# Node rows four chunks ahead of edge rows in the attention stage of a two-layer graph kernel, and the first loads of the final scatter inside it

## The diff under test

Node stages get a lead of their own, `AHEAD = 4` chunks more than before; node and edge items no longer share slots and signals: the edge chunk has its own slot for statistics (`EDGE = 2`), its own two slots for normalized rows (`e_normed`) and its own signals (`e_y`, `e_stats`, `e_aggr`, `e_log`, `e_rstd`, `e_done`, `e_out`), and the nodes go by a numbering of two items a chunk. In the last `EARLY = 4` steps of attention SP also issues, behind its store of the edge chunk, the load of one chunk for the final scatter (chunks 0 to 3). The order of the stages on each engine stays as it was, apart from the place of these loads. The diff, cut to its core:

```diff
+AHEAD = 4
+EARLY = 4
+        e_normed = part([2, TPC, D])
-        NORM = [("dense", NN), ("dst", NC), ("attend", 3 * NC)]
+        NORM = [("dense", NN), ("dst", NC), ("attend", NN)]
-        x_out = signal("x_out", 4, 16, [("dense", NN), ("attend", 3 * NC)])
+        x_out = signal("x_out", 4, 16, NODES)
+        e_done, e_out = signal("e_done", 1, 1, ATT), signal("e_out", 2, 16, ATT)
...
+            def att_store(c):
+                sp.wait_ge(e_done.of(c), e_done.after(c))
+                sp.dma_start(sorted_rows(attended, c), e_normed[:, c.slot(2), :, :]).then_inc(e_out.of(c), 16)
...
-            run(sp, "attend", [(3, flag_load), (2, node_load(0)), (2, node_load(1)), (0, att_store(0)),
-                               (0, att_store(1)), (0, att_store(2))], NC)
-            x_out.end(sp, "attend")
...
-            run(sp, "rest", [(0, rest_load)], NC)
+            def early_rest(c):
+                if isinstance(c.j, int) and c.index() >= NC - EARLY:
+                    one = At("rest", 0, c.index() - (NC - EARLY))
+                    f_turned.end(sp, "attend")
+                    done = At("attend", 0, one.u)
+                    sp.wait_ge(e_out.of(done), e_out.after(done))
+                    rest_load(one)
+            def later_rest(c):
+                if not isinstance(c.j, int) or c.index() >= EARLY:
+                    rest_load(c)
+            run(sp, "attend", [(3, flag_load), (AHEAD + 2, node_load(0)), (AHEAD + 2, node_load(1)), (0, att_store),
+                               (AHEAD, node_store(0)), (AHEAD, node_store(1)), (0, early_rest)], NC)
+            e_out.end(sp, "attend")
+            run(sp, "rest", [(U, later_rest)], NC)
...
-            run(pe, "attend", [(0, att_y), (2, att_turn(1)), (1, node_turn(0)), (2, att_turn(2)), (1, node_turn(1)),
-                                (0, node_y(0)), (2, att_qkv), (0, node_y(1)), (3, att_turn(0)), (2, att_logit)], NC)
+            run(pe, "attend", [(0, att_y), (2, att_turn(1)), (AHEAD + 1, node_turn(0)), (2, att_turn(2)),
+                               (AHEAD + 1, node_turn(1)), (AHEAD, node_y(0)), (2, att_qkv), (AHEAD, node_y(1)),
+                               (3, att_turn(0)), (2, att_logit)], NC)
...
-            run(act, "attend", [(2, att_keep(1)), (1, node_keep(0)), (2, att_keep(2)), (1, node_keep(1)), (0, root(0)),
-                                (1, att_exp), (0, root(1)), (0, node_norm(0)), (2, att_k), (1, att_reciprocal),
-                                (2, att_v), (3, att_keep(0)), (0, root(2)), (0, node_norm(1))], NC)
+            run(act, "attend", [(2, att_keep(1)), (AHEAD + 1, node_keep(0)), (2, att_keep(2)), (AHEAD + 1, node_keep(1)),
+                                (0, edge_root), (1, att_exp), (AHEAD, node_root(0)), (AHEAD, node_norm(0)), (2, att_k),
+                                (1, att_reciprocal), (2, att_v), (3, att_keep(0)), (AHEAD, node_root(1)),
+                                (AHEAD, node_norm(1))], NC)
...
+            def edge_norm(c):
+                rows = by_tile(bank[7][:, :])
+                dve.wait_ge(e_rstd.of(c), e_rstd.after(c))
+                dve.wait_ge(e_out.of(c), e_out.free(c))
+                for t in range(TPC):
+                    last = dve.tensor_scalar(e_normed[:, c.slot(2), t, :], rows[:, t, :], mv[:, EDGE, t, 0:1],
+                                             rstd[:, EDGE, t:t + 1], ALU.subtract, ALU.mult)
+                last.then_inc(e_done.of(c), 1)
...
-            run(dve, "attend", [(1, att_max), (0, att_measure(0)), (0, att_measure(1)), (0, att_norm),
-                                (0, node_shift(0)), (1, att_sums), (2, att_qk), (1, att_agg), (0, att_measure(2)),
-                                (0, node_shift(1))], NC)
+            run(dve, "attend", [(1, att_max), (0, edge_measure), (AHEAD, node_measure(0)), (0, edge_norm),
+                                (AHEAD, node_shift(0)), (1, att_sums), (2, att_qk), (1, att_agg),
+                                (AHEAD, node_measure(1)), (AHEAD, node_shift(1))], NC)
```

More of the change, by code:

```diff
@@ L431, in gnn_kernel @@
         a_agg = signal("a_agg", 2, 1, ATT)
-        def norm_slot(c):
-            return c.slot(3 if c.phase == "attend" else 2)
+        EDGE = 2
         def norm_rows(c):
-            return by_tile(bank[6 if c.u % 3 else 7][:, :]) if c.phase == "attend" else res[:, norm_slot(c), :, :]
+            return by_tile(bank[6][:, :]) if c.phase == "attend" else res[:, c.slot(2), :, :]
         def normed_by(c):
[L443 to L451, removed]
+            return n_node if c.phase == "attend" else n_done
         def wait_norm_slot(eng, c):
-            sig, what, ago = normed_by(c)
-            eng.wait_ge(sig.of(what), sig.after(what, ago))
+            sig = normed_by(c)
+            eng.wait_ge(sig.of(c), sig.after(c, 2))
         def turn_bank(c):
@@ L602, in node_load, with node_store @@
                 return f
-            def att_store(i):
+            def att_store(c):
+                sp.wait_ge(e_done.of(c), e_done.after(c))
+                sp.dma_start(sorted_rows(attended, c), e_normed[:, c.slot(2), :, :]).then_inc(e_out.of(c), 16)
+            def node_store(half):
                 def f(c):
[L606 to L611, removed]
-                return f
-            run(sp, "attend", [(3, flag_load), (2, node_load(0)), (2, node_load(1)), (0, att_store(0)),
-                               (0, att_store(1)), (0, att_store(2))], NC)
-            x_out.end(sp, "attend")
+                    node = c.item(2, half)
+                    if node.last:
+                        x_out.earlier(sp, node, NN)
+                    sp.wait_ge(n_node.of(node), n_node.after(node))
+                    sp.dma_start(file_rows(out, N, node), normed[:, node.slot(4), :, :]).then_inc(x_out.of(node), 16)
+                return f
             def rest_load(c):
@@ L1334, in measure @@
             def measure(c):
-                s, rows = norm_slot(c), norm_rows(c)
+                s, rows = c.slot(2), norm_rows(c)
                 for t in range(TPC):
@@ L1346, in norm @@
             def norm(c):
-                s, (sig, what, _) = norm_slot(c), normed_by(c)
+                s = c.slot(2)
                 dve.wait_ge(n_rstd.of(c), n_rstd.after(c))
@@ L1491, in att_agg, with edge_measure @@
             def att_agg(c):
-                s, item = c.slot(2), c.item(3, 0)
+                s = c.slot(2)
                 dve.wait_ge(a_rden.of(c), a_rden.after(c))
                 dve.wait_ge(a_num.of(c), a_num.after(c))
-                dve.wait_ge(y_done.of(item), y_done.after(item, 6))
+                dve.wait_ge(e_y.of(c), e_y.after(c, 2))
                 dve.tensor_tensor(agg[:, s, :], num[:, s, :], qr[:, :], ALU.mult).then_inc(a_agg.of(c), 1)
-            def att_measure(i):
+            def edge_measure(c):
+                rows = by_tile(bank[7][:, :])
+                dve.wait_ge(e_y.of(c), e_y.after(c))
+                dve.wait_ge(e_done.of(c), e_done.after(c, 1))
+                for t in range(TPC):
+                    last = dve.bn_stats(stats[:, EDGE, t, :], rows[:, t, :])
+                last.then_inc(e_stats.of(c), 1)
+                dve.wait_ge(e_stats.of(c), e_stats.after(c))
+                hold(dve, "dve")
+                for t in range(TPC):
+                    last = dve.bn_aggr(mv[:, EDGE, t, :], stats[:, EDGE, t, :])
+                last.then_inc(e_aggr.of(c), 1)
```

64 lines of the change are left out of this document (36 added, 28 removed).

## The program it belongs to

```
q = (x @ Wq)[src];  k = (x @ Wk)[dst];  v = (x @ Wv)[dst]
ek = edges @ Wek;   ev = edges @ Wev
attn = einsum('ehd,ehd->eh', q, (k + ek) * scale) @ W_exp
attn = softmax of attn over the edges of one src
agg  = segment_sum(attn * (v + ev), src)
out  = (x @ Wv - agg) @ W_out
result = layernorm(x + out)
```

## The kernel as it stood

| | us |
|---|---|
| median of 3 runs | 2701.67 |
| lowest and highest | 2696.53 to 2703.36 |
| the profiled execution's own time | 2704.47 |
| its span in the trace | 2702.6 |
| busy in the span: PE / DVE / ACT / POOL | 1864.5 / 1728.2 / 1095.7 / 1770.5 |

### Its profile

How to read it: one execution, slowest core, us unless ns; L and a number is a source line. 1 busy time by engine, 2 the same in 40 slices (tenths; PEclk the granted TensorE clock), 3 DMA queues, 4 the chain that set the end, 5 groups by cost and what they waited for, 6 DMA issues and landing times.

```text
span 2702.6 us, 43796 instructions
## 1 busy us (share of the span) xinstructions
PE 1864.5 (69%) x10441; PEld 1331.4 (49%) x10441; DVE 1728.2 (64%) x5671; ACT 1095.7 (41%) x2508; POOL 1770.5 (66%) x1895
## 2 busy tenths in 40 slices
PE   4536666999979999678777763878878878760000
PEld 2425655666646666455555542555555555540000
DVE  7766886777757777565555542878888888870000
ACT  7951111444434444122222221666666666650000
POOL 0045775767647665467777777777777777726776
PEclk6657998999989999788888886999999999985555
DMA  0014665998869998544444612444444454423331
GB/s 19 0 51 121 169 156 139 181 195 189 189 133 175 203 193 172 148 120 134 127 136 128 171 56 78 141 143 145 151 148 142 144 151 145 149 96 104 95 93 52
DMA packets 366724, 356.94 MB, mean 132 GB/s; under 512 B 46534, under 2 KB 288724, under 8 KB 366584
## 3 DMA queue, kind: packets, MB, share of 16 engines
q1 hardware_dynamic: 310136, 246.40, 30.0%
q0 software_dynamic: 56448, 109.10, 21.5%
HBM read 232.83 MB, written 129.11 MB: 134 GB/s over the span
## 4 chain that ended last, share of the span: by engine, by line
PE 32%; POOL 30%; issue 17%; DVE 12%; DMA 5%; ACT 1%; POOLq 1%; DVEq 0%; SPq 0%; ACTq 0%
POOL hsrc L663 13%; POOL GX L663 11%; PE bank L840 8%; PE bank L860 5%; POOL out_dram L717 4%; PE bank L888 4%; PE bank L762 3%; PE bank L880 3%; PE bank L878 3%; DMA GX<-in_x_dram,idx_a 2%; PE bank L917 2%; DVE hsrc L1212 2%; POOL x_prime L717 2%; PE bank L844 2%; DVE hsrc L1213 2%
## 5 line engine op out<-in xcount | busy, mean ns | idle before, releaser
L663 POOL DMA_INDIRECT GX<-mean_product,idx_a x392 | 409.9, 1046 | 127.7 <-issue 114.0
L663 POOL DMA_INDIRECT GX<-in_x_dram,idx_a x392 | 377.2, 962 | 118.3 <-issue 110.2
L1034 ACT ACTIVATE logv<-mv,eps 128x4 f32<-128x4 f32 x294 | 86.7, 295 | 584.2 <-DVE mv L1343 584.1
L840 PE MATMUL bank<-h,wt 128*128 128x512 f32 x588 | 318.1, 652 | 0.0
L717 POOL DMA_INDIRECT x_prime<-normed,idx_b x196 | 198.6, 1013 | 98.4 <-issue 93.0
L762 PE MATMUL bank<-ident,GX 128*128 128x128 f32 x588 | 106.6, 312 | 184.8 <-DMA GX<-in_x_dram,idx_a 146.5
L717 POOL DMA_INDIRECT out_dram<-XN,idx_b x196 | 192.6, 982 | 61.6 <-issue 53.0
L663 POOL DMA_INDIRECT hsrc<-x_prime,idx_d x196 | 191.8, 979 | 59.7 <-issue 59.7
L663 POOL DMA_INDIRECT GX<-in_edge_attr_dram,idx_a x196 | 188.8, 963 | 58.6 <-issue 54.8
L663 POOL DMA_INDIRECT hsrc<-x_prime,idx_c x196 | 185.3, 946 | 59.7 <-issue 59.7
L762 PE MATMUL bank<-ident,hsrc 128*128 128x128 f32 x468 | 88.7, 322 | 179.2 <-DMA hsrc<-x_prime,idx_d 81.9
(11 more groups left out here) (227 smaller groups left out, 4726.4 us busy)
## 6 DMA issues: line engine op xcount, KB each, us to landing
mean_product<-prod SPq DMA_DIRECT2D x147, 256.0 KB, 4.8
hsrc<-mean_product SPq DMA_DIRECT2D x147, 256.0 KB, 4.2
XN<-in_x_dram SPq DMA_DIRECT2D x98, 256.0 KB
x_prime<-normed SPq DMA_DIRECT2D x98, 256.0 KB
XN<-x_prime SPq DMA_DIRECT2D x98, 256.0 KB
out_dram<-normed SPq DMA_DIRECT2D x98, 256.0 KB
flag<-same_dst_row SPq DMA_DIRECT2D x147, 128.0 KB
XN<-low_row SPq DMA_DIRECT2D x98, 128.0 KB
```

The source lines that it names most:

```text
L663: pool.indirect_dma_start(buf[:, c.slot(U), t, :], None, table, bass.IndirectOffsetOnAxis(ap=idx[:, c.slot(U), t:t + 1], axis=0)).then_inc ...
L840: last = pe.matmul(psum[:, :], wt[:, T_R[i], :], before[:, c.slot(2), :], start=True, stop=not dst_phase)
L1034: act.activation(logv[:, s, :], mv[:, s, :, 1], ACT.Ln, bias=eps[:, 0:1]).then_inc(n_log.of(c), 1)
```

## Measured

The kernel now needs 1.1% less time.

The changed kernel takes 2669.68 us (median of 5 runs, 2668.24 to 2672.19), the kernel before 2700.93 us (5 runs): a ratio of 0.9887, 95% interval 0.9873 to 0.9900, 31.3 us less. The profiled execution took 2668.62 us (span 2666.8) against 2704.47, 35.9 us less.

The account below looks back on a forecast made before the run. POOL's issue of indirect DMAs was taken as the bound. A steady stream 15.2 us earlier plus three chunks less (15.5 us) gave 30.7 us: 2704.5 to 2673.8, less 2.8 for the median, 2671 us; range 2665 to 2679.

Parts of the forecast that it names:

- POOL is the pace and the steps are free: Attention's steady steps: POOL's gathers set 15.3 us a chunk, the other engines wait, and the reordering costs 0.
- own pace of 14.3 us: Attention steps of the engines other than POOL: 13.9 us plus 2.9 us once in eight steps, against POOL's 15.3.
- the cover: Attention: POOL being the pace hides the reordering; without it, added delay above 1.0 us a step costs 49 us per microsecond.
- The start: First attention steps: node work ahead of the edges was priced at 0, since POOL runs ahead by six chunks.
- The walk: Start of attention: four node chunks fill 1645 to 1693; edge steps end 8 to 12 us later, made good after six to eight more.
- upper bound: Start of attention: at most 5 us lost, if one gather is held for a third of a step.
- rival B: Attention steps: reordered steps become slower than POOL; at 2.0 us a step it costs 49 us, 2720 us; chance 0.04.
- The tail: Attention steps 46 to 48: without node work the scan of chunk 48 starts at 2403.35, before 2407.41.
- T: End of attention: time the last attended rows are ready, put at 2420.9 (before 2426.43), bounds 2419 to 2425.
- Early loads and scatters: Attention's end: chunks 0 to 2 scattered early, 5.16 us each; from 2425.2 the other 46 run without a gap to 2662.5.
- The rule against it: Early scatters beside DVE: by the skill's rule some 26 us each, ending about 2469, 38 us late; not adopted in the sum.
- The sum: Behind the last gather: steady scatters start 15.2 us earlier, three chunks less save 15.5 us, together 30.7 us.

Follow-up runs that it names:

- run 6: The changed kernel with AHEAD = 10 and EARLY = 8: 1.0016 (1.0001 to 1.0031) of the kernel before.
- run 8: The changed kernel with AHEAD = 5 and EARLY = 7: 0.9836 (0.9814 to 0.9858) of the kernel before.
- run 9: The kernel before with two of the four gathers of edge attributes left out in each chunk: 0.9758 (0.9716 to 0.9800) of the kernel before.
- run 10: The changed kernel with two of the four gathers of edge attributes left out in each chunk: 0.9734 (0.9657 to 0.9811) of the kernel before.
- run 4: The changed kernel with AHEAD = 6 and EARLY = 8: 0.9835 (0.9814 to 0.9855) of the kernel before.
- run 1: The changed kernel with EARLY = 0, so no early loads: 0.9948 (0.9932 to 0.9965) of the kernel before.
- run 3: The changed kernel with POOL also waiting for all stores of attended rows before its first scatter: 0.9941 (0.9921 to 0.9961) of the kernel before.
- run 2: The changed kernel with AHEAD = 0 and EARLY = 2: 0.9982 (0.9966 to 0.9999) of the kernel before.

## Review

### Why the prediction was right

*POOL is the pace and the steps are free.* Right: the gathers took 748.2 us against 750.1. The own pace of 14.3 us was read right: 14.2 to 14.4 in runs 6, 8, 9 and 10 while PE had rows in hand, though 14.4 to 14.6 in run 4. Runs 9 and 10 show what the cover hides: with POOL faster, two thirds of the gain are gone.

*The start.* The walk gave 8 to 12 us of delay for the edges and six to eight chunks to make it good; it was 12.5 us, and PE first waited for a gathered row again in step 12, some five later than I had reckoned. I had divided by the difference to the step of 13.9 us (1.4 us a chunk) and left out the hiccup of the loop that my own pace of 14.3 us holds; 12.5 us at 1.0 us a chunk come out right. The upper bound was argued with eight slots; the limit at every fourth chunk is four chunks, by the copy of indices in blocks of four. With a lead of 4 it does not matter (32 us in hand), with 10 it takes the whole gain (run 6). So rival B was right that a reordering can eat the gain, but for a longer lead and by the backlog of the start, not by slower steps.

*The tail.* Term by term, predicted and measured: turn to scan of 48, 8.85 and 8.46 us; scan to `agg`, 9.75 and 9.76; last product until DVE has it, 3.6 and 3.8; statistics to normalizing, 2.0 and 2.3. The last rows were turned 2.15 us after the end of the last gather and not 3.62 as before. T is 28.6 us after the last gather, for 30.0, and nearly all of that difference is the earlier turn, a term that I had left as it was. Reading the node-free step off the start of the stage, where the same work had been done without node rows, gave the term that the change shortens most (12.9 us to 8.5) to 0.4 us.

*Early loads and scatters.* Predicted: three chunks in the tail, each over before the next, and no gap from chunk 3 on; the stream at T + 4.3 and 46 chunks in 237.3 us. Measured: T + 4.2, and 2420.30 to 2657.4. Runs 1 and 3 show the parts apart: 18.7 us for loads and scatters together, 15.0 for the scatters alone; run 2 shows that without the lead the loads are worth 3.1.

*The rule against it.* The rule of the Trainium skill ("SBUF — State Buffer", the box "The DVE blocks DMA trap (SWDGE)"; its factor of about five in the section "A bandwidth-pool intuition that's wrong (but worth ruling out)") I had weighed against the change, and said that the rows before did not bear it out. By my own estimate the steady stream would have begun some 44 us late (2469 against 2425.2), not 38. Nothing of this size came: the tail is as long with the scatters in it as without (run 3). But a hold of this kind is in the traces, and I had overlooked it in the longest of my rows:

```profile
2324.43 0.68 DVE L1515 TENSOR_TENSOR hsrc<-hsrc 128x512 f32<-128x512 f32 x1
2324.45 1.47 POOL L674 DMA_INDIRECT hsrc<-x_prime,idx_d  x1 [0.30 <-issue]
...
2399.48 0.69 DVE L1491 TENSOR_TENSOR hsrc<-hsrc,flag 128x512 f32<-128x512 f32 x1
2399.84 1.19 POOL L728 DMA_INDIRECT out_dram<-XN,idx_b  x1 [0.30 <-issue]
```

Of the 600 indirect DMAs from the first gather to the end of the third early chunk 29 took longer than 1.05 us (1.08 to 1.47; most take 0.94 or 0.98). Each of the 29 began while DVE ran a `tensor_tensor` with both inputs in SBUF, 0.02 to 0.43 us after that began, and ended 0.81 to 0.86 us after it ended. In the kernel before it is 32 of 588, by the same 0.81 to 0.84 us. The other way round, every one that began 0.05 to 0.43 us into such an operation was held in the changed kernel's trace, and none that began with only a scan or an operation with an input in an accumulator bank beside it. Where both began within 0.04 us of each other the DMA mostly kept its 0.94 us and the `tensor_tensor` took 0.72 to 0.76 us instead of 0.69. It stays small because the operation lasts 0.69 us: some 9 us in the changed kernel's stretch and 10 in the one before, and 0.2 us in the early scatters. Such a `tensor_tensor` is not what the box names; no run here has the copy of DVE's that it speaks of, other than one of 128x1.

*The sum.* 30.7 us were predicted for the part behind the last gather, and 32.4 measured there. Of the 1.7 us between them 1.5 are the earlier turn of the last rows, which the change is not shown to have caused (see the last section); without it the sum is right to 0.2 us. The median of 2669.7 for my 2671 is closer than the parts: the profiled execution took 2668.6 where I had 2673.8, with 3.4 of the 5.2 us ahead of the last gather, and I had then taken off 2.8 us for the median, which came out 1.1 above the profiled execution. That these two cancel is luck.

*What I did not draw from it.* The prediction itself says that POOL idles between the early scatters, and does not say that this idleness, 16.4 us, is the next gain. Runs 4 and 8 take 15.0 and 14.0 us of it and beat both kernels: 0.984 of the kernel before.

### What to carry to other kernels

Where one engine's queue bounds two stages in turn, only the stretch from its last work of the one to its steady stream of the other counts: list what that stretch waits for, and take each thing out of it or lay the next stage's first work into it. Work moved ahead of a stage is free only while the engines that carry it are faster than the pacemaker. Here leads of 0, 2, 4, 5, 6 and 10 chunks put the first attended rows 53.6, 52.8, 66.1, 79.7, 92.2 and 144.9 us behind the first gather: two chunks cost nothing, since PE waited for rows anyway, and from four on each costs 13 us. That is paid back at the difference of the two paces, here 1 us in 15. And it must never grow past what the ring of slots lets the pacemaker run ahead, which a wait for a whole block halves here. A part of the kernel in which the same step already runs without the work that is to be removed gives a better price than any sum of durations.

### What the runs showed that I had not expected

The 1.5 us by which the last rows were turned sooner (2.15 us after the end of the last gather, before 3.62) are not explained. Within each trace the same distance, where PE waited for the rows, is 1.6 to 1.9 us for most chunks and up to 4.5 for others, with node rows in flight in both cases. For the last chunk it is 2.1 to 2.3 us in all eight traces with a lead in which all 12 gathers run, and 3.6 in the one trace of the kernel before (in run 2 PE came late and says nothing of it). Whether the node rows beside it did that stays open.

And a lead of 10, only 4 or 5 chunks more than in the fastest versions, costs about 50 us (2728.3 against 2678.1 in run 8 on the same chip) by one single wait of POOL's of 48.9 us: the price is nothing while POOL has something in hand at that wait, and then counts in full.

The short hold of POOL's indirect DMAs by some of DVE's `tensor_tensor` operations, told above, is in both kernels, and no run here removes it.
